# Two-layer graph network: three rotating score banks, two job banks, and new tables of jobs

**Trace summary.** The page is one execution under the profiler, slowest core; times in us unless marked ns, Lnnn a source line. Parts: engine busy times, 40 slices in busy tenths (PEclk is TensorE's granted clock), DMA queues, the critical chain, the costliest instruction groups (busy, mean ns, idle before and its releaser), DMA issues.

```text
span 1589.3 us, 29525 instructions
## 1 busy us (share of the span) xinstructions
PE 1496.4 (94%) x10120; PEld 1143.9 (72%) x10120; DVE 1291.2 (81%) x3876; ACT 1084.9 (68%) x2430; POOL 373.2 (23%) x322
## 2 busy tenths in 40 slices
PE   7899999999999999999999999999999999999986
PEld 5567777676777777777777777777777777777765
DVE  6979878798897978879688797988879798797864
ACT  5768676676766768667686766767667686676843
POOL 1014112131221313113141121313213141131301
PEclk9999999999999999999999999999999999999999
DMA  6011010111102011010110101111010110100100
GB/s 209 8 42 41 28 49 21 56 41 55 28 14 69 28 56 41 28 42 28 55 41 28 49 21 60 37 55 34 21 55 28 56 41 27 43 28 14 41 14 14
DMA packets 45203, 65.34 MB, mean 41 GB/s; under 512 B 3584, under 2 KB 23680, under 8 KB 45056
## 3 DMA queue, kind: packets, MB, share of 16 engines
q1 hardware_dynamic: 45056, 63.46, 12.9%
HBM read 55.06 MB, written 8.39 MB: 40 GB/s over the span
## 4 chain that ended last, share of the span: by engine, by line
PE 44%; DVE 28%; issue 22%; ACT 4%; POOL 1%; DMA 1%; SPq 0%; DVEq 0%; ACTq 0%; POOLq 0%
DVE probs L970 12%; PE job_bank L501 10%; PE job_bank L502 8%; PE job_bank L503 8%; PE score_bank L684 6%; PE out_bank L720 6%; PE turned_bank L694 5%; DVE x_lo L988 2%; DVE exp_bias L953 1%; DVE row_inv L962 1%; DVE head_lo L988 1%; DVE y L1053 1%; DVE k_lo L988 1%; POOL edge_lo L1159 1%; DVE stats L1034 1%
## 5 line engine op out<-in xcount | busy, mean ns | idle before, releaser
L953 DVE CUSTOM_DVE_ANT_0 probs<-score_bank,column_bias,row_neg_scale 128x512 f32<-128x512 f32 x512 | 381.6, 745 | 146.2 <-issue 145.5
L856 ACT ACTIVATE probs<-probs,exp_bias 128x512 f32<-128x512 f32 x512 | 368.9, 720 | 150.7 <-DVE exp_bias L953 150.0
L970 DVE SCALAR_TENSOR_TENSOR probs<-probs,row_inv,edge_row 128x512 f32<-128x512 f32 x512 | 437.0, 853 | 0.0
L864 ACT ACTIVATE turned<-turned_bank 128x512 f32<-128x512 f32 x512 | 302.5, 591 | 152.9 <-PE turned_bank L694 152.8
L694 PE MATMUL turned_bank<-ident,probs 128*128 128x128 f32 x2048 | 288.5, 277 | 5.4 <-ACT turned L864 5.4
L694 PEld LDWEIGHTS turned_bank<-ident,probs 128*128 128x128 f32 x2048 | 238.8, 142 | 55.1 <-issue 31.7
L1154 POOL TENSOR_TENSOR edge_row<-edge_row,adj_row 128x512 f32<-128x512 f32 x64 | 91.7, 1434 | 505.8 <-ACT edge_row L808 505.8
L720 PE MATMUL out_bank<-turned,value 128*64 128x256 f32 x1536 | 186.9, 385 | 1.1 <-DVE head_lo L988 1.1
L684 PE MATMUL score_bank<-k_hi,q_hi 64*128 64x512 f32 x512 | 130.3, 504 | 58.2 <-DVE exp_bias L953 53.0
L501 PE MATMUL job_bank<-hop_hi,edge_hi 128*128 128x258 f32 (+1 forms) x480 | 142.6, 297 | 6.1 <-POOL edge_lo L1159 6.1
L720 PEld LDWEIGHTS out_bank<-turned,value 128*64 128x64 f32 x1536 | 101.6, 136 | 58.9 <-issue 15.7
(11 more groups left out here) (180 smaller groups left out, 3125.1 us busy)
## 6 DMA issues: line engine op xcount, KB each, us to landing
adj_row<-in_adj_dram SPq DMA_DIRECT2D x16, 1024.0 KB, 6.6
adj_t<-in_adj_t_dram SPq DMA_DIRECT2D x64, 256.0 KB, 2.6
x_turned<-in_x_t_dram SPq DMA_DIRECT2D x16, 512.0 KB, 4.6
mix<-in_x_dram SPq DMA_DIRECT2D x16, 512.0 KB, 3.8
out_dram<-y SPq DMA_DIRECT2D x15, 512.0 KB, 3.1
adj_t<-in_L_gnn_W_qkv_dram SPq DMA_DIRECT2D x2, 512.0 KB, 5.9
mask_in<-in_nodemask_dram SPq DMA_DIRECT2D x16, 64.0 KB, 3.5
edge<-in_L_gnn_W_qkv_dram SPq DMA_DIRECT2D x1, 512.0 KB, 8.2
```

Of the source, the lines that this page charges most:

```text
L856: nc.scalar.activation(half, half, ACT.Exp, bias=exp_bias[:, u % 2:u % 2 + 1], scale=-1.0, accum_out=row_sum[:, i:i + 1]).then_inc(exp_wri ...
L864: nc.scalar.activation(turned[:, u % 2, :, i * P:(i + 1) * P], turned_bank[u % 2][:, :].rearrange("p (j i) -> p j i", j=NT), ACT.Copy).the ...
L953: nc.vector.tensor_tensor_reduce(out=unit_probs(s, u), in0=score_bank[u % 2][:, :], in1=column_bias[:, :], scale=row_neg_scale[:, i:i + 1] ...
L970: nc.vector.scalar_tensor_tensor(out=unit_probs(s - back, u), in0=unit_probs(s - back, u), scalar=row_inv[:, i:i + 1], in1=edge_row[:, til ...
```

**Old kernel.**

| | before |
|---|---|
| median of 3 runs | 1590.77 us (1589.1 to 1592.0) |
| the profiled execution | 1591.06 us |
| span in its profile | 1589.3 us |
| mean granted clock of TensorE | 0.975 |
| TensorE matmul busy (PE) | 1496.4 us, 94% |
| VectorE busy (DVE) | 1291.2 us, 81% |
| ScalarE busy (ACT) | 1084.9 us, 68% |
| GpSimd busy (POOL) | 373.2 us, 23% |

**Task.**

```python
# layer 0: graph attention, 8 heads of 64
qkv = (x @ W_qkv).reshape(B, N, HEADS, 3, DIM_HEAD)
dots = jnp.einsum('bhid,bhjd->bhij', q, k) * scale
attn = jax.nn.softmax(dots, axis=-1) * LA
attn = attn + LG * adj + LD * jnp.exp(-dist)
out = jnp.einsum('bhij,bhjd->bhid', attn, v)
x = _layernorm(x + out @ W_out + b_out)
# layer 1: two hops over weighted edges
e = jax.nn.leaky_relu(sj[:, None, :] + si[:, :, None] + ab[0], negative_slope=0.2)
alpha_matrix = A * jnp.exp(e)
transition = alpha_matrix / (jnp.sum(alpha_matrix, axis=-1, keepdims=True) + 1e-12)
for k in range(3):
    H = H + Xk @ Wk[k] + bk[k]
    Xk = jnp.einsum('bij,bjd->bid', transition, Xk)
x = _layernorm(x + relu(H))
```

**Modification.** The score banks become three, over which the units rotate, and the job banks two. A score pair waits for one read fewer. The tables place jobs and side works anew, and the first step no longer adds to the common tables but has its own. ScalarE gets explicit waits before it overwrites a query or key, and a split of the next graph's input also waits for the last value product. Tables that are cut here (the rest of the first step's and the last step's) change in the same manner.

```diff
@@ -23,52 +23,58 @@
 
 
 LAYER0_JOBS = [
-    (0.5, "query", 1), (1, "key", 1), (3, "value", 0), (3.25, "value", 1), (3.5, "value", 2), (6.5, "value", 3),
-    (8.25, "query", 2), (8.75, "key", 2), (19.5, "query", 3), (20, "key", 3)]
+    (0.25, "value", 0), (0.5, "value", 1), (2, "value", 2), (4, "query", 1), (5, "value", 3), (6.5, "key", 1),
+    (8, "query", 2), (8.5, "key", 2), (20.5, "query", 3), (22.25, "key", 3)]
 
 LAYER1_JOBS = [
-    (6.5, "out_product", 0), (6.75, "out_product", 1), (10, "x1_transpose", 0), (10.5, "x1_transpose", 1),
-    (12.5, "hop0", 0), (12.75, "hop0", 1), (14.25, "hop0", 2), (14.75, "hop0", 3), (15.5, "hop12", 0),
-    (15.5, "source_score", 0), (16, "hop12", 1), (20, "hop12", 2), (21, "hop12", 3), (22.25, "diffuse2", 0),
-    (22.5, "diffuse2", 1), (24, "diffuse2", 2), (24.25, "diffuse2", 3), (26.25, "diffuse1", 0),
-    (26.5, "diffuse1", 1), (26.75, "diffuse1", 2), (28.5, "diffuse1", 3)]
+    (6.5, "out_product", 0), (6.5, "out_product", 1), (10, "x1_transpose", 0), (10, "x1_transpose", 1),
+    (12, "hop0", 0), (12.75, "hop0", 1), (14.5, "hop0", 2), (15.25, "hop0", 3), (16, "hop12", 0),
+    (16.5, "source_score", 0), (18.75, "hop12", 1), (19.75, "hop12", 2), (21, "hop12", 3),
+    (22.75, "diffuse2", 0), (23.75, "diffuse2", 1), (24, "diffuse2", 2), (24, "diffuse2", 3),
+    (26, "diffuse1", 0), (26.25, "diffuse1", 1), (26.25, "diffuse1", 2), (26.5, "diffuse1", 3)]
 
 NEXT_JOBS = [
-    (26.75, "query", 0), (29.25, "key", 0)]
+    (27.75, "query", 0), (28.65, "key", 0)]
 
 LAYER0_SIDE = [
-    (0, "edge_exp", 2), (0, "edge_mask", 2), (1, "edge_exp", 3), (2, "edge_sum", 2), (2, "edge_sum", 3),
-    (3, "edge_mask", 3), (15, "head_split", 0), (24, "head_split", 1), (30, "head_split", 2),
-    (31, "keep_value", 0)]
+    (0, "edge_exp", 2), (3, "edge_sum", 2), (4, "edge_mask", 2), (5, "edge_exp", 3), (5, "edge_mask", 3),
+    (6, "edge_sum", 3), (13, "keep_value", 0), (16, "head_split", 0), (23, "head_split", 1),
+    (29, "head_split", 2)]
 NEXT_SIDE = [
-    (20, "x_split", 0), (24, "x_split", 1), (25, "edge_sum", 0), (27, "edge_sum", 1), (28, "edge_exp", 0),
-    (30, "edge_exp", 1), (31, "edge_mask", 0), (31, "edge_mask", 1)]
+    (23, "x_split", 0), (24, "x_split", 1), (27, "edge_sum", 0), (28, "edge_exp", 0), (28, "edge_sum", 1),
+    (30, "edge_exp", 1), (30, "edge_mask", 0), (31, "edge_mask", 1)]
 LAYER1_SIDE = [
     (5, "head_split", 3), (7, "stats0", 0), (7, "stats0", 1), (8, "moments0", 0), (10, "normalize0", 0),
-    (16, "edge_score", 0), (16, "alpha_exp", 0), (17, "edge_score", 1), (17, "alpha_exp", 1),
-    (17, "alpha_split", 0), (18, "edge_score", 2), (19, "alpha_exp", 2), (19, "edge_score", 3),
-    (20, "alpha_split", 1), (20, "alpha_exp", 3), (20, "alpha_split", 2), (22, "alpha_split", 3),
-    (25, "hop1_split", 0), (25, "hop1_split", 1), (29, "moments1", 0), (31, "normalize1", 0)]
+    (17, "edge_score", 0), (17, "alpha_exp", 0), (18, "edge_score", 1), (18, "edge_score", 2),
+    (18, "edge_score", 3), (18, "alpha_exp", 1), (19, "alpha_split", 0), (19, "alpha_split", 1),
+    (20, "alpha_exp", 2), (20, "alpha_exp", 3), (21, "alpha_split", 2), (22, "alpha_split", 3),
+    (25, "hop1_split", 0), (25, "hop1_split", 1), (28, "moments1", 0), (31, "normalize1", 0)]
 
 FIRST_JOBS = [
-    (5.25, "att_product", 0)]
+    (0, "query", 1), (1, "value", 0), (2, "att_product", 0), (2.5, "value", 1), (2.75, "key", 1),
+    (4, "value", 2), (6.5, "value", 3), (7.5, "query", 2), (9.25, "key", 2), (16.5, "query", 3), (20, "key", 3),
+    (26.25, "query", 0), (30.9, "key", 0)]
 FIRST_SIDE = [
...
 LAST_JOBS = [
...
@@ -77,7 +83,8 @@
 NORM_LAG = 2
 TURN_LAG = 4
 WEIGH_LAG = 7
-RING = 3
+RING = 2
+SCORE_BANKS = 3
 EARLY = 36
 LAST_RING = 6
 X_BIAS_SLOT = 14
@@ -90,10 +97,11 @@
 
 
     def __init__(self, layer0, layer1, following, first=False, last=False):
-        jobs = ((LAYER0_JOBS if layer0 else []) + (LAYER1_JOBS if layer1 and not last else []) +
-                (NEXT_JOBS if following else []) + (FIRST_JOBS if first else []) + (LAST_JOBS if last else []))
-        side = ((LAYER0_SIDE if layer0 else []) + (LAYER1_SIDE if layer1 and not last else []) +
-                (NEXT_SIDE if following else []) + (FIRST_SIDE if first else []) + (LAST_SIDE if last else []))
+        if first or last:
+            jobs, side = (FIRST_JOBS, FIRST_SIDE) if first else (LAST_JOBS, LAST_SIDE)
+        else:
+            jobs = (LAYER0_JOBS if layer0 else []) + (LAYER1_JOBS if layer1 else []) + (NEXT_JOBS if following else [])
+            side = (LAYER0_SIDE if layer0 else []) + (LAYER1_SIDE if layer1 else []) + (NEXT_SIDE if following else [])
         self.last = last
         self.jobs = sorted(jobs, key=lambda j: j[0])
         self.layer0, self.layer1 = layer0, layer1
@@ -137,7 +145,6 @@
 FULL.follow(SECOND)
 FINAL.follow(FULL)
 LAST.follow(FINAL)
-assert len(FULL.jobs) % RING == 0
 FULL.previous = FULL
 
 
@@ -277,7 +284,7 @@
         mask_col_u8 = sb("mask_col_u8", [P, B * NT], U8)
 
         bank = [ctx.enter_context(nc.psum_tensor(f"job_bank{i}", [P, 512], F32)) for i in range(RING)]
-        score_bank = [ctx.enter_context(nc.psum_tensor(f"score_bank{i}", [P, 512], F32)) for i in range(2)]
+        score_bank = [ctx.enter_context(nc.psum_tensor(f"score_bank{i}", [P, 512], F32)) for i in range(SCORE_BANKS)]
         turned_bank = [ctx.enter_context(nc.psum_tensor(f"turned_bank{i}", [P, 512], F32)) for i in range(2)]
         bank += [*score_bank, turned_bank[1]]
         out_bank = ctx.enter_context(nc.psum_tensor("out_bank", [P, 512], F32))
@@ -288,6 +295,9 @@
 
         def row_tile(u):
             return u // 2 % NT
+
+        def unit_scores(s, u):
+            return score_bank[(s * UNITS + u) % SCORE_BANKS]
 
         def unit_probs(s, u):
             return probs[:, (s * UNITS + u) % BUFS, :]
@@ -593,6 +603,11 @@
                             keep_clock(AFTER_DIFFUSE)
                     return
                 b = begin(plan, s, name, index)
+
+                def x1_ready(t):
+                    if index == 0:
+                        split_ready(plan, s, "x1_transpose", t)
+
                 if name == "x1_transpose":
                     for t in range(NT):
                         if index == 0 and plan.last:
@@ -640,18 +655,15 @@
                                              [head_rows(t, 2 * index + half)
                                               + (wout_hi[:, t, :], wout_lo[:, t, :]) for t in range(HT)])
                 elif name == "hop0":
-                    def ready(t):
-                        if index == 0:
-                            split_ready(plan, s, "x1_transpose", t)
                     last = split_product(b[:, 0:D + 2], [(x1_hi[:, t, tile(index)], x1_lo[:, t, tile(index)],
-                                                          w0_hi[:, t, :], w0_lo[:, t, :]) for t in range(KT)], ready)
+                                                          w0_hi[:, t, :], w0_lo[:, t, :]) for t in range(KT)], x1_ready)
                 elif name == "source_score":
                     hop0_written.wait(pe, s, NT)
                     for t in range(NT):
                         last = nc.tensor.transpose(b[:, tile(t)], node_scores[:, t, 1:2].broadcast_to([P, P]), ident[:, :])
                 elif name == "hop12":
                     last = split_product(b[:, :], [(x1_hi[:, t, tile(index)], x1_lo[:, t, tile(index)],
-                                                    w12_hi[:, t, :], w12_lo[:, t, :]) for t in range(KT)])
+                                                    w12_hi[:, t, :], w12_lo[:, t, :]) for t in range(KT)], x1_ready)
                 elif name == "diffuse2":
                     def ready(j):
                         if index == 0:
@@ -677,11 +689,11 @@
                     split_written.wait(pe, s, 0)
                 elif row_tile(u) == 0:
                     split_ready(plan, s, "key", pair)
-                exp_bias_written.wait(pe, s, u)
+                exp_bias_written.wait(pe, s, u + 2 - SCORE_BANKS)
                 for step, (q, k) in enumerate(((q_hi, k_hi), (q_hi, k_lo), (q_lo, k_hi))):
                     for head in range(2):
                         rows = slice(head * DH, (head + 1) * DH)
-                        last = nc.tensor.matmul(score_bank[head][:, :], q[rows, pair % 2, cols], k[rows, pair % 2, :],
+                        last = nc.tensor.matmul(unit_scores(s, u + head)[:, :], q[rows, pair % 2, cols], k[rows, pair % 2, :],
                                                 start=(step == 0), stop=(step == 2))
                         if step == 2:
                             last.then_inc(scores_done.sem, 1)
@@ -775,7 +787,7 @@
                 elif name == "x_split":
                     x_turned_loaded.wait(act, s, 1, 16, back=-1)
                     if plan.layer0:
-                        job_done.wait(act, s, plan.order["key", HEADS // 2 - 1] + 1)
```

(31 more changed lines are left out.)

**Predicted.** The prediction took TensorE as the engine nearest its limit in a full step. Score waits (42 us) plus clock loss (24 us), less new job-bank waits (10 us), gave 56 us, so 1535 us; range 1494 to 1590 us.

**Outcome.** The kernel now needs 3.0% less time.

The kernel after took 1543.76 us, the median of 4 runs (1539.33 to 1544.77), against 1590.83 us before (4 runs): a ratio of 0.970, 95% interval 0.9678 to 0.9721, so 47 us less.

A forecast was written before the change was run, and what follows sets the result against it.

The forecast's parts named there:

- the gain lies in this wait: TensorE's score pairs waiting for VectorE's reads, 53.0 us in all: four fifths, 42 us, were to be gained.
- the clock behind the wait gives back 24 of 40 us: TensorE's lowered granted clock, about 40 us lost over the execution: three fifths, 24 us, were to come back.
- the tables act on the same wait, by moving masks and splits: At a step's start, where VectorE is full: tables move edge masks and splits away; no size of its own.
- The strongest way to the other side: Seven of 33 jobs per step wait 0.60 + 0.60 us for banks: 126 us, about 1624 us; slower given 0.14.
- The 10 us set down for them: New waits of jobs for the two job banks, taken off the expected gain: 10 us.
- the new first step needs no price: The new first step was left unpriced, because its idle time is small.
- the clock's term: Three fifths of the loss by TensorE's lowered granted clock, 24 of about 40 us, expected back.
- the waits' term less the new ones: TensorE's score waits, 42 us expected back, less 10 us of new waits for job banks.

**Why the prediction was right in direction and range, and where it missed.**

The main cause is the third score bank. In the kernel before, the first score pair of each graph waited 2.57 us until VectorE had read the last unit of the graph before, and TensorE went on at half clock (granted clock 0.50). With three banks the pair needs only the unit before that one, which VectorE has read earlier. With the full wait put back into the new kernel, and nothing else, it took 1613.85 us instead of 1543.76 us, 70.1 us more. When the first pair of a graph alone was then given the shorter wait again, 56.7 of these 70.1 us went away.

- **That the gain lies in this wait: right.** It was priced at 42 of the 53.0 us; the row went to 0.7 us. Of the 53.0 us, 15 x 2.57 = 38.6 us stood at the first pairs; the rest was one wait of 0.65 us at a later pair of each step, and waits in the first step. Not all of it became time: TensorE's idle time fell by 37.4 us, for one thing because transposes wait 16.0 us for ScalarE's copies where they waited 5.4 us.
- **That the clock behind the wait gives back 24 of 40 us: too high.** The granted clock rose from 0.975 to 0.994, about 30 us of full-speed work, but TensorE's busy time fell by 14.3 us only. With filler products that kept the clock at 0.994 in the old kernel, where the first pair still waited for VectorE's read, 14.7 us came off. There the old products themselves took 26.8 us less, and 12.1 us of that turned into other waits: 8.1 us of the transposes for ScalarE's copies, 4.0 us of the score pairs.
- **That the tables act on the same wait, by moving masks and splits: wrong for the tables alone.** With the new tables on the old banks the kernel took 1592.56 us, no different from before, and the first pair still waited 2.67 us. No mask stood ahead of the read that this pair waits for: the old tables have two in slot 31 behind it. The new tables do move two splits away from between the last two reads, but they put one of the masks there instead. Moving the splits counts only with the third bank: with the new banks and the old tables the first pair still waited 1.80 us, for one of these splits. What the tables do above all is make two job banks enough: the new banks with the old tables took 1733.46 us, 9% more than before, with 136 us of waits for job banks.
- **The strongest way to the other side, 1624 us by waits for job banks: a real danger, and under-priced.** It happened with the old tables, at 1733.46 us. With the new tables the waits of jobs did not grow: together they were 15.9 us before and are 15.5 us after. The 10 us set down for them are not there; about as much, 10.6 us, was lost at the transposes, and of that 8.2 us were lost with the new tables on the old banks too.
- **That the new first step needs no price: wrong.** With the first step composed from the common tables the new kernel took 1536.40 us, 7.4 us less (3.6 us by the profiled executions). With the first step's own tables, which put a split into the last slot, the next step's first pair waits 2.13 us for it.

That the forecast of 1535 us came within 8.8 us of the measured time is in part luck. By the profiled executions the clock's term was 10 us too high (24 us against 14.3 us of busy time), the waits' term less the new ones was 5 us too low (42 - 10 = 32 us against 37.4 us of idle time), and the first step was left out.

So bank and tables are each useless or harmful alone and gain 47 us together. What two job banks cost under the new tables is open in part. With the full wait at every pair, two job banks took 1613.85 us and three took 1592.56 us. In these two profiles TensorE's idle time is nearly the same, 95.7 us and 92.9 us, and its busy time is 22.2 us longer with two. Its granted clock is lower with two, 0.968 against 0.978; an estimate from these figures makes that 0.032 x 1612.5 - 0.022 x 1587.5 = 16.7 us of full-speed work. Why it is lower, no run shows. The new table of the last step and ScalarE's added waits were not measured by themselves.

The eight banks explain why the two parts come together: the kernel holds two for scores, three for jobs, two for transposes and one for the result, and a third for scores had to come from somewhere. The Trainium skill, "PSUM — Partial Sum Buffer", section "Specifications (TRN2)", gives eight banks per partition of 512 FP32 values each; no run here tries for a ninth.

**What to carry to other kernels.**

Before counting on a further buffer, find the one place in the period where its wait ends last, and ask what the consumer does between the two reads; here a normalization and an edge mask stood between them, and the pair could start 2.7 us earlier. Then ask what the pair waits for next; with the old tables that was a split, and most of the wait stayed. A buffer that is taken from another ring has to be paid for in the order of the work, so judge the two changes together: alone, the first cost 9% and the second brought nothing. A wait on a running count of many things, like the splits here, waits for whatever was put last, so moving an unrelated work into the last slot can stop the start of the next round.

**What the runs showed of the hardware.**

A gap of 2.57 us in TensorE's work, once per step, was followed by a granted clock of 0.50, the lower of its two levels, at 764 to 768 us of before, and the mean granted clock was 0.98 or 0.96 in every full step of before. A gap of 2.13 us in the second step of after was followed by half clock too: the granted clock was 0.50 from 93.00 to 96.25 us. The low stretch is not of one length: ten of the thirteen full steps of before took 95.8 to 96.0 us at a mean clock of 0.98, three 97.3 to 97.4 us at 0.96, with the same work in the same order. Where TensorE has no such gap, in after, every step from the fourth to the last full one took 92.30 us, the same to 0.01 us. Products of 512 columns start 0.43 us apart at half clock (764.70 and 765.13 us in the chain of before) and 0.23 us apart at full clock (740.43 and 740.66 us in the timeline of after). The Trainium skill, "TensorE: Matmul & The Clock Gate", section "Wait — 56ns, not 53.3ns?", states 426.7 ns for 512 columns at 1.2 GHz, with which the trace agrees, and 215.7 ns at 2.4 GHz, where these products took some 0.23 us; here the measurement decides.
